# Small experts of a token pipeline: first layer in fp32 on two row tiles, second on two column tiles, one bank each for third layer and sum

## The chip, the cores and the metric

The kernel runs on one core of one Trainium2 chip. The metric is the device time of one execution in microseconds (us). Matmuls run on TensorE (PE in the profile; its weight loads are PEld), the other engines are VectorE (DVE), ScalarE (ACT), GpSimd (POOL) and SyncE (SP), which issues the DMAs.

## What is computed

The whole kernel is a tokenizer, a Mamba block, a mixture of small experts, an attention block and a mixture of wide experts over 64 sequences of 248 steps with 64 features. The change is in the small experts alone. Every step goes through a shared network and four experts, and the two best experts are added with their gate weights (the weights come from an earlier stage):

```python
B, A = (1024, 8); IN, OUT = (64, 64); SH1, SH2 = (64, 128); EH1, EH2 = (128, 64); E, TOPK = (4, 2)
def _shared_mlp(x, W1, b1, W2, b2, W3, b3):
    h = jax.nn.relu(x @ W1 + b1)
    h = jax.nn.relu(h @ W2 + b2)
    return h @ W3 + b3
def _experts_mlp(x, eW1, eb1, eW2, eb2, eW3, eb3):
    h = jax.nn.relu(jnp.einsum('baf,efh->ebah', x, eW1) + eb1[:, None, None, :])
    h = jax.nn.relu(jnp.einsum('ebah,ehg->ebag', h, eW2) + eb2[:, None, None, :])
    o = jnp.einsum('ebag,ego->ebao', h, eW3) + eb3[:, None, None, :]
    return jnp.moveaxis(o, 0, -1)
```

The output is the shared network's result, plus the weighted experts, plus the stage's input (the residual).

## The kernel before

`small_experts` works on 31 chunks of four steps of all 64 sequences on two halves of the partitions. The transposed input xT of a chunk has 128 partitions (two steps of 64 features, one in partitions 0 to 63, the other in 64 to 127) and 256 columns. A chunk is five units: unit 0 is the shared network, units 1 to 4 the experts. A unit has three layers:

- `one(j)` on TensorE writes a bank a_ps (two, in turn). The shared network takes one fp32 matmul with block-diagonal weights w1s. An expert takes three bf16 matmuls for each of the two steps: `Split` cuts the chunk into bf16 parts of fp32 accuracy (four ScalarE copies in `act_high`, two VectorE subtractions in `dve_rest`, three ScalarE copies in `act_middle`, two VectorE subtractions in `dve_low`), `SplitWeights.prepare` does the same to the weights once, with seven VectorE operations, and `product` multiplies. `relu_one` on ScalarE then reads 512 columns at once.
- `two(j)` is two fp32 matmuls of 256 columns into a bank b_ps (two, in turn). For an expert the weights of step a are padded with zeros to 128 outputs, and the two matmuls add up in one bank. `relu_two` is on VectorE.
- `three(j)` of an expert is two fp32 matmuls of 128 columns into y_ps (two banks, in turn); `weigh(j)` on VectorE multiplies by the gate weights, and `add_up` on GpSimd adds to acc. `three(0)` writes the gate-weighted biases (17 rows of contraction) and the shared third layer into acc_ps (one bank for each of two slots); `finish` on VectorE adds acc_ps and acc into new, which is stored.

An fp32 matmul stands in the profile as two passes, each a weight load and a MATMUL instruction. The order on each engine is written by hand in a list that `pipeline` runs through once a chunk, with each step's lag: lag 1 is the chunk under way, lag 0 the next one. On TensorE it is

```python
order = [(1, one(2)), (1, two(1)), (1, three(0)), (1, one(3)), (1, two(2)), (1, three(1)),
         (1, one(4)), (1, two(3)), (1, three(2)), (0, one(0)), (1, two(4)), (1, three(3)),
         (0, one(1)), (0, two(0)), (1, three(4))]
```

and on VectorE the end of the list is relu_two(0) of the next chunk, weigh(4), finish. `wait_two_back` holds the re-use of the a and b buffers until the unit two back is done, `wait_two_experts_back` does so for y_ps, and `wait_reuse` for the slot's acc_ps. Before the loop SP waits for seven memsets of VectorE, issues 25 weight loads, and only then the loads of the chunks.

Of the kernel before, what the change touches and what calls it, by code (L numbers as in the profile page):

```python
# [11 lines left out]
P = 128  # L12
# [160 lines left out]
def number(t, s):  # L173
    return t * SLOTS + s
# [1446 lines left out]
def small_experts(nc, io, h_in, h_out, xT, weights, ident):  # L1621
# [3 lines left out]
    with Scope(nc, "moe1") as sc:  # L1625
        slots = range(SLOTS)
        x = Split(sc, xT)
# [4 lines left out]
        w1 = SplitWeights(sc, "w1", E * P)  # L1632
        w2 = [sc.sb(f"w2{a}", [P, E, P]) for a in range(2)]
# [9 lines left out]
        a_ps, b_ps, y_ps = ([sc.bank(f"{n}{r}") for r in range(2)] for n in ("a_ps", "b_ps", "y_ps"))  # L1643
        acc_ps = [sc.bank(f"acc_ps{s}") for s in slots]
# [4 lines left out]
        one_done, one_ready, two_done, two_ready, three_done, weighed, added = (  # L1649
            sc.sem(n) for n in ("one_done", "one_ready", "two_done", "two_ready", "three_done", "weighed", "added"))  # L1650
        rows_turned, rows_kept, wT_ready, new_ready = (
            sc.sem(n) for n in ("rows_turned", "rows_kept", "wT_ready", "new_ready"))
        LOADS = 16 * (7 * 2 + 3 + 2 * LC)
# [13 lines left out]

        def wait_two_experts_back(eng, done, t, s, j):
            if not (is_job(t, s, 0) and j < 3):
                eng.wait_ge(done, expert(t, s, j) - 1)  # L1670

        with nc.Block() as block:
            @block.sync
            def _(sp):
                sp.wait_ge(zeroed, 7)
# [3 lines left out]
                for a in range(2):  # L1679
                    rows = slice(a * D, (a + 1) * D)  # L1680
                    put(w1.full[rows, :].rearrange("f (e h) -> f e h", e=E), io["eW1"].rearrange("e f h -> f e h"))
                    put(w1s[rows, rows], io["sW1"])
                    put(w2s[a][rows, :], io["sW2"])
                    put(b1s[rows, :], io["sb1"].rearrange("(p a) -> p a", a=1))
                    put(w2[a][:, :, rows], io["eW2"].rearrange("e h g -> h e g"))
                    put(w3[rows, :, rows], io["eW3"].rearrange("e g o -> g e o"))
                    put(b2[rows, :], io["eb2"].rearrange("e g -> g e"), slow=True)
# [20 lines left out]
            def _(pe):  # L1708
                turn_weights(pe, None, weights, ROW, y_ps, wT_all, ident, rows_turned, rows_kept)()
                pe.wait_ge(weights_in, LOADS)  # L1710
                pe.wait_ge(w1.done, 7)
                pe.wait_ge(rows_kept, -(-CHUNKS * P // 512))

                def one(j):
                    def step(t, s):
                        if j == 0:
                            x.pe_wait(pe, t, s)
                        wait_two_back(pe, one_ready, t, s, j)
                        bank = a_ps[(s + j) % 2]
                        if j == 0:  # L1720
                            last = pe.matmul(bank[:, 0:COLS], w1s[:, :], x.chunk(t, s), start=True, stop=True)
                        else:
                            for a in range(2):
                                last = w1.product(pe, bank[:, a * COLS:(a + 1) * COLS], x, s, a,
                                                  slice((j - 1) * P, j * P))
# [3 lines left out]
                def two(j):  # L1729
                    def step(t, s):  # L1730
# [3 lines left out]
                        for a in range(2):  # L1734
# [3 lines left out]
                            else:  # L1738
                                last = pe.matmul(b_ps[r][:, 0:COLS], w2[a][:, j - 1, :], a_sb[r][:, a, :],
                                                 start=(a == 0), stop=(a == 1))  # L1740
# [3 lines left out]
                def three(j):  # L1744
                    def step(t, s):
                        pe.wait_ge(two_ready, unit(t, s, j) + 1)
                        mine = b_sb[(s + j) % 2]
                        if j == 0:

                            pe.wait_ge(wT_ready, number(t, s) + 1)  # L1750
                            wait_reuse(pe, new_ready, t, s)
                            pe.matmul(acc_ps[s][:, 0:LC * D], wT[s][:, :], b3[:, :], start=True, stop=False,
                                      skip_group_check=True)
                            for r in range(LC):
                                at = (r // 2) * P
                                last = pe.matmul(acc_ps[s][:, r * D:(r + 1) * D], mine[:, r % 2, at:at + P], w3s[:, :],
                                                 start=False, stop=(r == LC - 1), skip_group_check=True)
                        else:
                            wait_two_experts_back(pe, weighed, t, s, j)
                            for q in range(LC // 2):  # L1760
                                last = pe.matmul(y_ps[j % 2][:, q * P:(q + 1) * P], mine[:, 0, q * P:(q + 1) * P],
# [10 lines left out]
            def _(act):  # L1772
                turn_weights(None, act, weights, ROW, y_ps, wT_all, ident, rows_turned, rows_kept)()
                act.wait_ge(weights_in, LOADS)

                def relu_one(*nets):
                    def step(t, s):
                        for j in nets:
# [3 lines left out]
                            cols = COLS if j == 0 else 2 * COLS  # L1782
                            act.activation(a_sb[r][:, :, :].rearrange("p a c -> p (a c)")[:, 0:cols],
                                           a_ps[r][:, 0:cols], ACT.Relu,
                                           bias=b1s[:, :] if j == 0 else b1[:, j - 1:j]).then_inc(one_ready, 1)
                    return step

                def high(t, s):

                    wait_reuse(act, one_done, t, s, per=NETS)  # L1790
                    x.act_high(act, t, s)

                def middle(t, s):
                    x.act_middle(act, t, s)
# [6 lines left out]
                pipeline(act, CHUNKS, SLOTS, [(0, high), (1, relu_one(2)), (1, keep_row), (0, middle), (1, relu_one(3, 4)),  # L1801
# [3 lines left out]
            def _(dve):  # L1805
                for tile in (w1s, w2s[0], w2s[1]):
                    dve.memset(tile[:, :], 0.0).then_inc(zeroed, 1)
                for tile in (w2[0], w2[1], w3):
                    dve.memset(tile[:, :, :], 0.0).then_inc(zeroed, 1)
                dve.memset(b3[:, :], 0.0).then_inc(zeroed, 1)  # L1810
                dve.wait_ge(weights_in, LOADS)
                w1.prepare(dve)
# [12 lines left out]
                def weigh(j):  # L1825
                    def step(t, s):
# [3 lines left out]
                        dve.tensor_tensor(wy[j % 2][:, :, :], y_ps[j % 2][:, 0:LC * D].rearrange("p (r d) -> p r d", d=D),  # L1830
# [3 lines left out]
                def finish(t, s):  # L1834
# [4 lines left out]
                    dve.tensor_tensor(new[s][:, :, :], acc_ps[s][:, 0:LC * D].rearrange("p (r d) -> p r d", d=D),  # L1839
                                      acc[s][:, :, :], ALU.add).then_inc(new_ready, 1)  # L1840

                def rest(t, s):
                    x.dve_rest(dve, t, s)

# [723 lines left out]
```

## Time and profile before

| | before |
|---|---|
| time, median of 3 runs | 4331.56 us (4331.38 to 4335.94) |
| profiled execution: its time | 4339.35 us |
| profiled execution: its span | 4337.5 us |
| PE busy | 3379.6 us (78%) |
| DVE busy | 3258.9 us (75%) |
| ACT busy | 1803.6 us (42%) |
| POOL busy | 2379.3 us (55%) |
| mean granted TensorE clock | 0.894 of full |

A profile is of one execution, slightly longer than the median run. Line numbers (L1739) are those of the kernel before. Times in the trace count from the span's start. The stage that the change touches runs from 2635 to 3033 us of the span, between two barriers of all engines. In a timeline a row gives the start, the time from there to the end of the last instruction in it, the engine, the line, what is written and read, the shape (contraction*outputs for TensorE, then the moving operand), the count, and in brackets how long the engine had been idle and what ended that. A matmul's own duration includes its way through the array, so the next one starts before it ends: what a step costs TensorE is read from one start to the next.

### The profile page before, as it was taken

What the parts mean: (1) busy time and instruction counts of PE and PEld (TensorE: products, weight loads), DVE (VectorE), ACT (ScalarE), POOL (GpSimd) and SP (SyncE); (2) the same over time, 40 slices, a digit from 0 to 9 for tenths busy, and PEclk for the clock granted to TensorE, in tenths of its full rate; (3) what the DMA queues carried; (4) which work ended last, traced back from release to release, by engine and by line L of the source; (5) the groups of instructions that cost most, each with busy time, mean ns of one, the idle gap of its engine ahead of it and who ended that gap; (6) DMA issues with size and microseconds to landing.
All of it is one profiled execution on the core that took longest, in us unless ns stands there. A gap on an engine that the chain in (4) does not pass through costs nothing. (4 is left out here: it accounts for less than half of the span.)

```text
span 4337.5 us, 64117 instructions
## 1 busy us (share of the span) xinstructions
PE 3379.6 (78%) x17158; PEld 2067.1 (48%) x17158; DVE 3258.9 (75%) x4545; ACT 1803.6 (42%) x3223; POOL 2379.3 (55%) x1525
## 2 busy tenths in 40 slices
PE   7767875677777677777675866998798984999999
PEld 3433332233233233222233755777576773666666
DVE  5659997999999999999995775555454437555555
ACT  1217674444444444444442333554222333444443
POOL 5526666888998989989985751222221003222222
PEclk9878887988998999999997767999899995999999
DMA  1213335555655555556552220000000112322222
GB/s 56 59 53 127 146 132 190 191 194 189 211 191 192 196 194 198 202 190 198 190 194 64 82 65 20 22 22 21 20 16 14 36 35 61 68 67 64 62 61 51
DMA packets 201502, 471.09 MB, mean 109 GB/s; under 512 B 54760, under 2 KB 117336, under 8 KB 193240
## 3 DMA queue, kind: packets, MB, share of 16 engines
q1 hardware_dynamic: 201432, 470.23, 33.8%
q8 instruction: 34, 0.56, 0.1%
q14 instruction: 36, 0.29, 0.0%
HBM read 390.40 MB, written 79.74 MB: 108 GB/s over the span
## 5 line engine op out<-in xcount | busy, mean ns | idle before, releaser
L1056 POOL TENSOR_TENSOR scan.part<-scan.state,scan.bc 128x992 f32<-128x992 f32 x512 | 1158.6, 2288 | 166.2 <-DVE scan.state L1004 88.9
L890 PE MATMUL scan.y_ps<-scan.part,keep.ident 128*128 128x496 f32 x2048 | 970.6, 611 | 268.0 <-POOL scan.part L1056 267.8
L943 ACT ACTIVATE scan.decay_ps<-scan.ins,scan.a_neg 128x494 f32<-128x494 f32 x1024 | 689.9, 676 | 870.0 <-DVE scan.state L1004 870.0
L1004 DVE TENSOR_TENSOR_SCAN scan.state<-scan.decay_ps,scan.drive 128x496 f32<-128x496 f32 x832 | 929.7, 1166 | 0.0
L890 PEld LDWEIGHTS scan.y_ps<-scan.part,keep.ident 128*128 128x128 f32 x2048 | 373.6, 196 | 842.8 <-POOL scan.part L1056 525.2
L987 DVE TENSOR_TENSOR scan.drive<-scan.dtu_ps,scan.bc 128x992 f32<-128x992 f32 x416 | 483.6, 1163 | 7.1 <-ACT scan.dtu_ps L935 7.1
L2492 POOL TENSOR_TENSOR moe2.accT<-moe2.accT,moe2.wy 128x256 f32<-128x256 f32 x217 | 160.5, 740 | 526.0 <-DVE moe2.wy L2453 526.0
L2443 DVE TENSOR_SCALAR moe2.hid<-moe2.hid_ps,moe2.b 128x512 f32<-128x512 f32 x248 | 186.2, 751 | 201.8 <-PE moe2.hid_ps L1617 199.9
L2410 ACT ACTIVATE moe2.hid<-moe2.hid_ps,moe2.b 128x512 f32<-128x512 f32 x248 | 170.4, 687 | 365.5 <-PE moe2.hid_ps L1617 365.5
L1617 PE MATMUL moe2.hid_ps<-moe2.x_top,moe2.w_high 128*128 128x256 bf16 x992 | 273.5, 276 | 18.8 <-DVE moe2.x_low L1581 18.8
L913 PE MATMUL scan.y_ps<-scan.ins,scan.d_diag 128*128 128x496 f32 x128 | 114.5, 1049 | 212.2 <-DVE scan.gated L1011 189.0
L1617 PE MATMUL moe2.hid_ps<-moe2.x_top,moe2.w_middle 128*128 128x256 bf16 x992 | 271.4, 274 | 0.0
L1617 PE MATMUL moe2.hid_ps<-moe2.x_low,moe2.w_low 128*128 128x256 bf16 x992 | 271.3, 274 | 0.0
L2371 PE MATMUL moe2.y_ps<-moe2.hid,moe2.w 128*64 128x256 f32 x1984 | 268.7, 392 | 0.0
L1046 POOL TENSOR_TENSOR scan.pdrive<-scan.dtu,scan.bc 128x992 f32<-128x992 f32 x96 | 219.7, 2289 | 0.0
L1004 DVE TENSOR_TENSOR_SCAN scan.state<-scan.decay_ps,scan.pdrive 128x496 f32<-128x496 f32 x192 | 216.6, 1168 | 0.0
L325 PE MATMUL tok.taps_ps<-tok.xt,tok.w 128*128 128x506 f32 (+1 forms) x320 | 173.1, 695 | 10.9 <-DMA tok.knobs<-tok_alpha 10.7
L749 POOL TENSOR_TENSOR min.lost<-min.expo,min.back 128x496 f32<-128x496 f32 x64 | 92.4, 1462 | 153.0 <-DVE min.back L737 153.0
L913 PEld LDWEIGHTS scan.y_ps<-scan.ins,scan.d_diag 128*128 128x128 f32 x128 | 36.5, 314 | 269.2 <-issue 263.9
L2371 PEld LDWEIGHTS moe2.y_ps<-moe2.hid,moe2.w 128*64 128x64 f32 x1984 | 120.4, 136 | 88.1 <-issue 52.1
L2254 POOL TENSOR_TENSOR attend.oldb<-attend.old,attend.bo 128x256 f32<-128x256 f32 x31 | 22.5, 726 | 246.6 <-DMA attend.old<-h 246.6
L1617 PEld LDWEIGHTS moe2.hid_ps<-moe2.x_top,moe2.w_high 128*128 128x128 bf16 x992 | 96.9, 98 | 110.9 <-issue 102.1
(309 smaller groups left out, 6592.8 us busy)
## 6 DMA issues: line engine op xcount, KB each, us to landing
scan.bc<-rates SPq DMA_DIRECT2D x512, 496.0 KB, 4.3
scan.ins<-spill SPq DMA_DIRECT2D x32, 1488.0 KB, 7.9
spill<-min.kept SPq DMA_DIRECT2D x32, 992.0 KB, 3.8
moe2.gates<-spread SPq DMA_DIRECT2D x62, 512.0 KB, 6.2
spill<-min.steps SPq DMA_DIRECT2D x32, 496.0 KB
tok.xt<-xT SPq DMA_DIRECT2D x16, 512.0 KB, 8.5
tokens<-tok.h SPq DMA_DIRECT2D x16, 248.0 KB
tokens<-tok.xn SPq DMA_DIRECT2D x16, 248.0 KB
```

The source lines that it names most:

```text
L325: last = pe.matmul(taps_ps[a][:, :].rearrange("p (b t) -> p b t", b=2)[:, :, 0:steps], w[:, j, :], xt[s][:, 2 * a:2 * a + 2, j:j + steps], ...
L890: last = pe.matmul(y_ps[k][:, 0:PAIR], ident[:, :], part[n % DEPTH][:, k, :], start=False, stop=(n == STATES - 1))
L943: act.activation(decay[k][:, :, 1:L], dt[:, :, 1:L], ACT.Exp, scale=a_neg[:, k, n:n + 1]).then_inc(decay_ready, 1)
L987: dve.tensor_tensor(drive[n % DEPTH][:, :, :], dtu_ps[:, :, 0:PAIR], over_tiles(bc[n % RING][:, 0, :], KH), ALU.mult).then_inc(driven, 1)
L1004: dve.tensor_tensor_scan(state[n % DEPTH][:, k, :], decay_ps[k][:, 0:PAIR], source[:, k, :], 0.0, ALU.mult, ALU.add).then_inc(scanned, 1)
L1046: pool.tensor_tensor(pdrive[at % 2][:, :, :], dtu[s][:, :, :], over_tiles(bc[n % RING][:, 0, :], KH), ALU.mult).then_inc(pool_driven, 1)
L1056: pool.tensor_tensor(part[n % DEPTH][:, :, :], state[n % DEPTH][:, :, :], over_tiles(bc[n % RING][:, 1, :], KH), ALU.mult).then_inc(parted, 1)
L1617: last = pe.matmul(out, w[:, cols], part[s][a][:, :], start=(n == 0), stop=(n == 2))
L2371: last = pe.matmul(y_ps[e % 2][a * D:(a + 1) * D, 0:COLS], w2[:, e, k, :], hid[e % 2][k][:, a, :], start=(k == 0), stop=(k == KE - 1))
L2410: act.activation(hid[e % 2][0][:, :, :].rearrange("p a c -> p (a c)"), hid_ps[e % 2][0][:, :], ACT.Relu, bias=b1[:, e, 0:1]).then_inc(hid_ ...
L2443: dve.tensor_scalar(hid[e % 2][1][:, :, :].rearrange("p a c -> p (a c)"), hid_ps[e % 2][1][:, :], b1[:, e, 1:2], 0.0, ALU.add, ALU.max).th ...
L2492: pool.tensor_tensor(accT[s][:, :], accT[s][:, :], wy[(s + e) % 2][:, :], ALU.add).then_inc(added, 1)
```

## The change

The expert's first layer is done in fp32 straight from a copy `now` of the chunk: step a's matmul uses weight rows and data of partitions 64a to 64a+63 and writes a bank of its own, so a_ps has four banks. The expert's second layer has unpadded weights of 64 outputs, and step a's matmul writes partitions 64a to 64a+63 of b_ps, with no sum of two. To stay within eight banks y_ps and acc_ps have one each: an expert's `three` waits until the previous expert has been weighed, and `three(0)` until the previous chunk has been finished. All splitting is gone from ScalarE, VectorE and the start; `relu_one` has two ACTIVATEs of 256 columns. A `sem_inc` on TensorE stands before each `one`. There are five memsets and 24 weight loads. The order lists lose the splitting steps and are otherwise as they were.

```diff
-        x = Split(sc, xT)
+        now = [sc.sb(f"now{s}", [P, COLS]) for s in slots]
+        rows = [slice(a * D, (a + 1) * D) for a in range(2)]
...
-        w1 = SplitWeights(sc, "w1", E * P)
-        w2 = [sc.sb(f"w2{a}", [P, E, P]) for a in range(2)]
+        w1 = sc.sb("w1", [P, E * P])
+        w2 = sc.sb("w2", [P, E, D])
...
-        a_ps, b_ps, y_ps = ([sc.bank(f"{n}{r}") for r in range(2)] for n in ("a_ps", "b_ps", "y_ps"))
-        acc_ps = [sc.bank(f"acc_ps{s}") for s in slots]
+        a_ps = [[sc.bank(f"a_ps{r}{a}") for a in range(2)] for r in range(2)]
+        b_ps = [sc.bank(f"b_ps{r}") for r in range(2)]
+        y_ps, acc_ps = sc.bank("y_ps"), sc.bank("acc_ps")
+        now_ready, seen = sc.sem("now_ready"), sc.sem("seen")
...
-        LOADS = 16 * (7 * 2 + 3 + 2 * LC)
+        LOADS = 16 * (6 * 2 + 4 + 2 * LC)
...
+
+        def wait_expert_back(eng, done, t, s, j):
+            if not (is_job(t, s, 0) and j < 2):
+                eng.wait_ge(done, expert(t, s, j))
...
-                sp.wait_ge(zeroed, 7)
+                sp.wait_ge(zeroed, 5)
...
+                put(w2[:, :, :], io["eW2"].rearrange("e h g -> h e g"))
...
-                turn_weights(pe, None, weights, ROW, y_ps, wT_all, ident, rows_turned, rows_kept)()
+                turn_weights(pe, None, weights, ROW, b_ps, wT_all, ident, rows_turned, rows_kept)()
...
-                pe.wait_ge(w1.done, 7)
...
                 def one(j):
                     def step(t, s):
                         if j == 0:
-                            x.pe_wait(pe, t, s)
+                            pe.wait_ge(now_ready, number(t, s) + 1)
                         wait_two_back(pe, one_ready, t, s, j)
-                        bank = a_ps[(s + j) % 2]
+                        banks = a_ps[(s + j) % 2]
+
+                        pe.sem_inc(seen, 1)
                         if j == 0:
-                            last = pe.matmul(bank[:, 0:COLS], w1s[:, :], x.chunk(t, s), start=True, stop=True)
+                            last = pe.matmul(banks[0][:, 0:COLS], w1s[:, :], now[s][:, :], start=True, stop=True)
                         else:
                             for a in range(2):
-                                last = w1.product(pe, bank[:, a * COLS:(a + 1) * COLS], x, s, a,
-                                                  slice((j - 1) * P, j * P))
+                                last = pe.matmul(banks[a][:, 0:COLS], w1[rows[a], (j - 1) * P:j * P],
+                                                 now[s][rows[a], :], start=True, stop=True, skip_group_check=True)
                         last.then_inc(one_done, 1)
                     return step
...
@@ -1736,8 +1745,8 @@
                                 last = pe.matmul(b_ps[r][:, a * COLS:(a + 1) * COLS], w2s[a][:, :], a_sb[r][:, 0, :],
                                                  start=True, stop=True)
                             else:
-                                last = pe.matmul(b_ps[r][:, 0:COLS], w2[a][:, j - 1, :], a_sb[r][:, a, :],
-                                                 start=(a == 0), stop=(a == 1))
+                                last = pe.matmul(b_ps[r][rows[a], 0:COLS], w2[:, j - 1, :], a_sb[r][:, a, :],
+                                                 start=True, stop=True)
...
@@ -1748,17 +1757,18 @@
                         if j == 0:
 
                             pe.wait_ge(wT_ready, number(t, s) + 1)
-                            wait_reuse(pe, new_ready, t, s)
-                            pe.matmul(acc_ps[s][:, 0:LC * D], wT[s][:, :], b3[:, :], start=True, stop=False,
+                            if not is_job(t, s, 0):
+                                pe.wait_ge(new_ready, number(t, s))
+                            pe.matmul(acc_ps[:, 0:LC * D], wT[s][:, :], b3[:, :], start=True, stop=False,
...
                                 at = (r // 2) * P
-                                last = pe.matmul(acc_ps[s][:, r * D:(r + 1) * D], mine[:, r % 2, at:at + P], w3s[:, :],
+                                last = pe.matmul(acc_ps[:, r * D:(r + 1) * D], mine[:, r % 2, at:at + P], w3s[:, :],
                                                  start=False, stop=(r == LC - 1), skip_group_check=True)
                         else:
-                            wait_two_experts_back(pe, weighed, t, s, j)
+                            wait_expert_back(pe, weighed, t, s, j)
                             for q in range(LC // 2):
-                                last = pe.matmul(y_ps[j % 2][:, q * P:(q + 1) * P], mine[:, 0, q * P:(q + 1) * P],
+                                last = pe.matmul(y_ps[:, q * P:(q + 1) * P], mine[:, 0, q * P:(q + 1) * P],
                                                  w3[:, j - 1, :], start=True, stop=True)
...
@@ -1779,37 +1789,33 @@
                             r = (s + j) % 2
                             act.wait_ge(one_done, unit(t, s, j) + 1)
                             wait_two_back(act, two_done, t, s, j)
-                            cols = COLS if j == 0 else 2 * COLS
-                            act.activation(a_sb[r][:, :, :].rearrange("p a c -> p (a c)")[:, 0:cols],
-                                           a_ps[r][:, 0:cols], ACT.Relu,
-                                           bias=b1s[:, :] if j == 0 else b1[:, j - 1:j]).then_inc(one_ready, 1)
+                            for a in range(1 if j == 0 else 2):
+                                last = act.activation(a_sb[r][:, a, :], a_ps[r][a][:, 0:COLS], ACT.Relu,
+                                                      bias=b1s[:, :] if j == 0 else b1[:, j - 1:j])
+                            last.then_inc(one_ready, 1)
...
-                def high(t, s):
+                def keep_now(t, s):
 
                     wait_reuse(act, one_done, t, s, per=NETS)
-                    x.act_high(act, t, s)
-
-                def middle(t, s):
-                    x.act_middle(act, t, s)
+                    act.activation(now[s][:, :], xT[:, bass.ds(number(t, s) * COLS, COLS)],
+                                   ACT.Copy).then_inc(now_ready, 1)
...
-                pipeline(act, CHUNKS, SLOTS, [(0, high), (1, relu_one(2)), (1, keep_row), (0, middle), (1, relu_one(3, 4)),
+                pipeline(act, CHUNKS, SLOTS, [(0, keep_now), (1, relu_one(2)), (1, keep_row), (1, relu_one(3, 4)),
                                               (0, relu_one(0, 1))])
...
                 for tile in (w1s, w2s[0], w2s[1]):
                     dve.memset(tile[:, :], 0.0).then_inc(zeroed, 1)
-                for tile in (w2[0], w2[1], w3):
-                    dve.memset(tile[:, :, :], 0.0).then_inc(zeroed, 1)
+                dve.memset(w3[:, :, :], 0.0).then_inc(zeroed, 1)
                 dve.memset(b3[:, :], 0.0).then_inc(zeroed, 1)
                 dve.wait_ge(weights_in, LOADS)
-                w1.prepare(dve)
...
@@ -1827,7 +1833,7 @@
                         dve.wait_ge(three_done, unit(t, s, j) + 1)
                         wait_two_experts_back(dve, added, t, s, j)
                         mine = weights[:, bass.ds(number(t, s), 1), j - 1:LC * E:E].rearrange("p a r -> p (a r)")
-                        dve.tensor_tensor(wy[j % 2][:, :, :], y_ps[j % 2][:, 0:LC * D].rearrange("p (r d) -> p r d", d=D),
+                        dve.tensor_tensor(wy[j % 2][:, :, :], y_ps[:, 0:LC * D].rearrange("p (r d) -> p r d", d=D),
                                           over_features(mine), ALU.mult).then_inc(weighed, 1)
...
-                    dve.tensor_tensor(new[s][:, :, :], acc_ps[s][:, 0:LC * D].rearrange("p (r d) -> p r d", d=D),
+                    dve.tensor_tensor(new[s][:, :, :], acc_ps[:, 0:LC * D].rearrange("p (r d) -> p r d", d=D),
                                       acc[s][:, :, :], ALU.add).then_inc(new_ready, 1)
...
-                def rest(t, s):
-                    x.dve_rest(dve, t, s)
-
-                def low(t, s):
-                    x.dve_low(dve, t, s)
-                pipeline(dve, CHUNKS, SLOTS, [(0, rest), (1, relu_two(1)), (1, relu_two(2)), (1, weigh(1)), (0, low),
+                pipeline(dve, CHUNKS, SLOTS, [(1, relu_two(1)), (1, relu_two(2)), (1, weigh(1)),
                                               (1, relu_two(3)), (1, weigh(2)), (1, relu_two(4)), (1, weigh(3)),
                                               (0, relu_two(0)), (1, weigh(4)), (1, finish)])
```

## Rows read from the trace of the kernel before

**Rows 1.** The page's first line: the span.

```profile
span 4337.5 us, 64117 instructions
```

**Rows 2.** Windows: stretch, length, busy us (count) of the engines, clock, DMA.

```profile
2700.00:3000.00 300.00, 280.45 (x1818) 238.37 (x1818) 165.89 (x352) 156.24 (x329) 72.86 (x100) 1.00 0.09 22
3340.00:3560.00 220.00, 202.89 (x1628) 173.70 (x1628) 87.41 (x146) 86.54 (x205) 19.62 (x27) 0.99 0.13 33
```

**Rows 3.** Instructions of one tile: count, ns (min/median/max), first and last start.

```profile
L1752 PE MATMUL moe1.acc_ps<-moe1.b,moe1.wT x62: 374/412/473, 2665.2 to 3020.4; 17*128 17x256 f32 x62
```

**Rows 4.** Timeline, PE, one chunk of the small experts.

```profile
2800.58 0.69 PE L1721 MATMUL moe1.a_ps<-keep.xT,moe1.w1s 128*128 x2 [0.24 <-issue]
...
2803.07 1.03 PE L1736 MATMUL moe1.b_ps<-moe1.a_sb,moe1.w2s 128*128 128x256 f32 x4
2803.94 0.61 PE L1761 MATMUL moe1.y_ps<-moe1.w,moe1.b_sb 128*128 128x128 f32 x4
2804.39 0.27 PE L1617 MATMUL moe1.a_ps<-moe1.x_top,moe1.w_high 128*128 128x256 bf16 x1
...
2805.04 1.03 PE L1739 MATMUL moe1.b_ps<-moe1.a_sb,moe1.w 128*128 128x256 f32 x4
2806.56 0.67 PE L1752 MATMUL moe1.acc_ps<-moe1.b,moe1.wT 17*128 17x256 f32 x2 [0.49 <-issue]
...
2808.09 0.27 PE L1617 MATMUL moe1.a_ps<-moe1.x_top,moe1.w_high 128*128 128x256 bf16 x1
...
2812.49 0.69 PE L1721 MATMUL moe1.a_ps<-keep.xT,moe1.w1s 128*128 x2 [0.31 <-DVE moe1.x_low L1581]
```

**Rows 5.** Waits from 2700 to 3000: us in total, times, longest.

```profile
PE moe1.acc_ps L1752 <- ACT moe1.wT L1799: 6.2, 12, 0.5
```

**Rows 6.** Timeline, PE, attention stage: full array, row tiles, full array.

```profile
3401.07 0.50 PE L2160 MATMUL attend.o_ps<-attend.v,att.maps 128*128 128x128 f32 x3
3401.50 1.13 PE L2138 MATMUL attend.v_ps<-attend.wv,attend.now 64*128 64x256 f32 x8
3402.47 0.60 PE L2149 MATMUL attend.g_ps<-attend.now,attend.wg 64*128 64x256 f32 x4
3402.99 0.44 PE L2170 MATMUL attend.o_ps<-keep.ident,attend.o 128*128 128x128 f32 x2
```

**Rows 7.** Timeline, PE, wide experts: full array, column tiles, full array.

```profile
4000.98 0.27 PE L1617 MATMUL moe2.hid_ps<-moe2.x_low,moe2.w_low 128*128 128x256 bf16 x1
4001.19 1.08 PE L2371 MATMUL moe2.y_ps<-moe2.hid,moe2.w 128*64 128x256 f32 x8
4002.20 0.28 PE L1617 MATMUL moe2.hid_ps<-moe2.x_top,moe2.w_high 128*128 128x256 bf16 x1
```

**Rows 8.** Timeline, DVE, end of one chunk.

```profile
2804.24 0.75 DVE L1820 TENSOR_SCALAR moe1.b_sb<-moe1.b_ps,moe1.b2s 128x512 f32<-128x512 f32 x1 [0.99 <-PE moe1.b_ps L1736]
2804.90 0.41 DVE L1830 TENSOR_TENSOR moe1.wy<-moe1.y_ps,gate1.weights 128x256 f32<-128x256 f32 x1
2806.25 0.42 DVE L1839 TENSOR_TENSOR moe1.new<-moe1.acc_ps,moe1.acc 128x256 f32<-128x256 f32 x1 [0.93 <-POOL moe1.acc L1862]
```

**Rows 9.** Timeline, POOL, the same chunk's last addition.

```profile
2805.40 0.72 POOL L1862 TENSOR_TENSOR moe1.acc<-moe1.acc,moe1.wy 128x256 f32<-128x256 f32 x1 [1.35 <-DVE moe1.wy L1830]
```

**Rows 10.** Timeline, ACT: a relu of 256 columns, and the copy wT.

```profile
2801.39 0.47 ACT L1783 ACTIVATE moe1.a_sb<-moe1.a_ps,moe1.b1s 128x256 f32<-128x256 f32 x1 [1.64 <-PE moe1.a_ps L1721]
...
2806.16 0.29 ACT L1799 ACTIVATE moe1.wT<-moe1.wT_all 17x128 f32 x1
```

**Rows 11.** Start of the stage: timeline of DVE, ACT and PE.

```profile
2635.74 1.57 DVE L1809 MEMSET moe1.w<- 128x512 f32 x3
...
2651.77 0.42 ACT L1560 ACTIVATE moe1.x_top<-keep.xT 64x256 bf16<-64x256 f32 x1 [9.60 <-DMA moe1.b<-sb]
...
2658.64 1.19 PE L1721 MATMUL moe1.a_ps<-keep.xT,moe1.w1s 128*128 128x256 f32 x2 [16.98 <-DVE moe1.x_low L1581]
```

**Rows 12.** One tile's weight loads as SP issues them: ns min/median/max.

```profile
L1678 SPq DMA_DIRECT2D moe1.w_full<-eW x2: 617/636/655, 2637.6 to 2642.2; - x2
```

More of the change, by code:

```diff
@@ L1648, in small_experts @@
         stored = [sc.sem(f"stored{s}") for s in slots]
-        one_done, one_ready, two_done, two_ready, three_done, weighed, added = (
-            sc.sem(n) for n in ("one_done", "one_ready", "two_done", "two_ready", "three_done", "weighed", "added"))
+        one_ready, two_done, two_ready, three_done, weighed, added = (
+            sc.sem(n) for n in ("one_ready", "two_done", "two_ready", "three_done", "weighed", "added"))
+        one_done = sc.sem("one_done")
         rows_turned, rows_kept, wT_ready, new_ready = (
             sc.sem(n) for n in ("rows_turned", "rows_kept", "wT_ready", "new_ready"))
-        LOADS = 16 * (7 * 2 + 3 + 2 * LC)
+        LOADS = 16 * (6 * 2 + 4 + 2 * LC)
         def unit(t, s, j):
@@ L1679, in _ @@
                 for a in range(2):
[L1680 to L1687, printed above, removed]
+                    mine = rows[a]
+                    put(w1[mine, :].rearrange("f (e h) -> f e h", e=E), io["eW1"].rearrange("e f h -> f e h"))
+                    put(w1s[mine, mine], io["sW1"])
+                    put(w2s[a][mine, :], io["sW2"])
+                    put(b1s[mine, :], io["sb1"].rearrange("(p a) -> p a", a=1))
+                    put(w3[mine, :, mine], io["eW3"].rearrange("e g o -> g e o"))
+                    put(b2[mine, :], io["eb2"].rearrange("e g -> g e"), slow=True)
+                put(w2[:, :, :], io["eW2"].rearrange("e h g -> h e g"))
                 put(w3s[:, :], io["sW3"])
@@ L1772, in _ @@
             def _(act):
-                turn_weights(None, act, weights, ROW, y_ps, wT_all, ident, rows_turned, rows_kept)()
+                turn_weights(None, act, weights, ROW, b_ps, wT_all, ident, rows_turned, rows_kept)()
                 act.wait_ge(weights_in, LOADS)
```

## The prediction

> **What bounds the kernel now.** I read the views from the whole to the chunk. The page's first line gives the span, 4337.5 us [rows 1]; the profiled execution took 4339.35 us, 7.8 us over the median of 4331.56. The windows of the stage that changes come next: from 2700 to 3000 us TensorE is busy 280.45 of 300 us, VectorE 166, ScalarE 156 and GpSimd 73, at the full clock of 2.4 GHz [rows 2]. So the stage goes by TensorE, and a saving on VectorE or ScalarE counts only where TensorE waits for it. The tile view of acc_ps gives the pace: its bias matmul runs once a chunk, first at 2665.2 and last at 3020.4, so 30 periods take 355.2 us, 11.84 us each [rows 3]. The timeline of one chunk then shows what a step costs TensorE, read from one start to the next [rows 4]: a two(j) 2803.94 - 2803.07 = 0.87 us (four passes of 0.217), a three(j) 0.45, an expert's one(j) 0.65 (six bf16 matmuls of 0.109), and three(0) from its bias matmul on 2808.09 - 2806.56 = 1.53. TensorE loses time at two places. Before three(0), two(1) has issued its four passes by 2805.04 + 0.87 = 2805.91, and the bias matmul starts at 2806.56, 0.65 later: 0.1 of it is a change of array mode (below), 0.55 a wait. The waits view puts it to the copy wT [rows 5], which ends at 2806.16 + 0.29 = 2806.45 behind a full ScalarE queue [rows 10]. Before one(0) it idles some 0.3 for the last bf16 part x_low [rows 4].
>
> **The two tiled layers.** An expert's first layer is now two fp32 matmuls that use half the rows each. The attention stage does just that: v_ps has eight passes of form 64*128 with 256 columns, and the next group starts 0.97 us later [rows 6]. One after the other they would take 8 x 0.217 = 1.74, so the two halves run side by side, 0.217 a pair of passes. Column halves run side by side too: eight passes of form 128*64 in moe2.y_ps, and the next group starts 1.01 us later [rows 7]. So a first layer takes 0.43 of bare time instead of 0.65, a second layer 0.43 instead of 0.87.
>
> **The changes of mode.** This is not free, since one, two and three now alternate between row halves, column halves and the full array. Full to rows: of the o_ps group at 3401.07 the third pass of 0.11 is issued by 3401.40, v_ps starts at 3401.50, so 0.10 late; and v_ps takes 0.97 - 0.87 = 0.10 more inside, since the second pass waits for weights that could not be loaded ahead [rows 6]. That is 0.20. Rows to full: g_ps is issued by 3402.47 + 0.43 = 3402.90, the next starts at 3402.99: 0.09, and some 0.05 inside a step of 128 columns, as in three(0), or 0.10 inside one of 256. Full to columns: 4000.98 + 0.11 = 4001.09, start 4001.19, 0.10 late [rows 7]; of the 1.01 - 0.87 = 0.14 behind it I give 0.10 to the exit, as after the rows, and 0.04 to the second pass, whose load has half the outputs. So 0.14 for the entry into columns and 0.10 for the exit, with again 0.05 inside the fp32 step that follows. Rows to columns directly, in three places a chunk, is in no row of before. Its lower bound is the 0.09 of any exit [rows 6], its upper one both halves of the dearest change and an exit, 0.30; I take 0.14, from the entry into column mode, because entries cost by the load that follows them. The rule that speaks against this change is in the Trainium skill, TensorEngine Tiling (Array Packing), Key Properties: changing the tiling mode drains the TensorE. The rows agree, and show how much: a pass of g_ps lasts 0.38 and its successor starts about 0.31 after it instead of 0.22.
>
> **TensorE in the new period.** From the bias matmul to the end of the next chunk's two(0): three(0) 1.53; one(3), one(4) and one(1) 3 x (0.43 + 0.20) = 1.89; two(2), two(3) and two(4) 3 x (0.43 + 0.14) = 1.71; three(1), three(2) and three(3) 3 x (0.45 + 0.14) = 1.77; one(0) 0.43; two(0) 0.87 + 0.19. Sum 8.39. Then come three(4) 0.45, one(2) 0.63, two(1) 0.57 and a change of mode 0.10: 10.14 in all, against 11.84.
>
> **What is late next.** Of this 1.7 us most is not to be had, because acc_ps is one bank now: three(0) waits until finish of the chunk before has read it. The chain that ends there starts at two(0), since relu_two(0) stands ahead of weigh(4) and finish on VectorE. In the chunk shown two(0) is issued by 2803.94; relu_two(0) starts at 2804.24, weigh(4) at 2804.90, the last addition at 2805.40, finish at 2806.25, and it ends at 2806.67 [rows 8, 9]: 2.73 us. Add 0.11 from a release to the matmul, as from wT's end 2806.45 to 2806.56: 2.84. TensorE itself needs only 0.45 + 0.63 + 0.57 + 0.10 = 1.75 there, so it waits 1.1 us, twice what it waits there now. Nothing on this chain gets shorter: the operations, their sizes and their order are the same. Queued behind this wait on TensorE are one(3) and all after it; behind finish on VectorE only relu_two(1), which three(1) needs 2.8 us later. The period is 8.39 + 2.84 = 11.23, 0.61 less than 11.84, and over 30 periods 18.3 us less.
>
> **The other waits.** y_ps is one bank: three(2) waits for weigh(1), three(3) for weigh(2). VectorE starts relu_two 0.30 after the second layer is issued, and the one of 512 columns hands over after 0.66 (2804.24 to 2804.90); an expert's has 256, so weigh starts by 0.96, or 0.30 after three(j) is issued (0.59 + 0.30 = 0.89), ends 0.41 later, and TensorE could go on at 0.96 + 0.41 + 0.11 = 1.48 after two(2) or two(3) [rows 4, 8]. It comes to three(2) after three(1), one(4) and two(3), 0.59 + 0.63 + 0.57 = 1.79, and to three(3) after three(2), one(0) and two(4), 0.59 + 0.43 + 0.57 = 1.59. Both are covered, the second by little. ScalarE's relu_one is two ACTIVATEs of 0.47 [rows 10], 0.95 at most. A relu starts 0.28 after its layer is issued (2800.58 + 0.43 + 0.10 inside = 2801.11, start 2801.39), so TensorE could go on at 0.28 + 0.95 + 0.11 = 1.34, and two(3) comes 0.57 + 0.59 + 0.63 = 1.79 after one(3). wT follows relu_one(2): two(0)'s end + 0.45 + 0.63 + 0.28 + 0.95 + 0.29 = 2.60, just ahead of finish's 2.73; it costs nothing as long as finish is the later, and the splits that fill ScalarE today are gone. keep_now, one copy, runs a chunk ahead. The sem_inc on TensorE's sequencer: at least nothing, since the sequencer runs ahead of the array, at most 0.1 a place behind a wait; I take zero.
>
> **Start and end.** The first matmul waits for the weights, then for their seven splitting steps and the chunk's own: the load lands at 2651.77 and the matmul starts at 2658.64 [rows 11], 6.87 us. In its place stand one copy of 0.42 and the release of 0.11: 6.3 saved. Two of the three big memsets go, 2/3 of 1.57 = 1.05, and one load of 0.64 [rows 11, 12], which the SP queue passes straight on: 1.7. Together 8.0. The first units run at 1.2 GHz (a pair of passes lasts 1.19 there and 0.69 later [rows 4, 11]), where shorter products save twice as much: 0.5 more, an estimate for the units before the first bias matmul. At the end no next chunk fills the gaps between two(4), three(3) and three(4), so these wait for the single bank y_ps: 0.3 lost, also an estimate. Sum: -18.3 - 8.0 - 0.5 + 0.3 = -26.5 us. The profiled execution would go from 4339.35 to 4312.9, the median from 4331.6 to 4305.
>
> **The rivals.** (1) Slower: a change of mode costs more than I read. Ten of them lie between the bias matmul and two(0)'s end, where nothing absorbs them (three more lie under the wait). At 26.5 / 30 / 10 = 0.09 us more for each the gain is gone. If each drained a whole pass (0.38 - 0.22 = 0.16) and then waited for a fp32 load of 0.19, it would be 0.35 instead of 0.16, 1.9 us a chunk, and 4362 us. [rows 6, 7] speak against it, the direct step from rows to columns has no row; dearer alone, to its bound of 0.30, its two places in the chain give 30 x 2 x 0.16 = 10 us, 4315. (2) The halves don't run side by side here, so the change doesn't do what it says: six products in the chain by 0.43, 2.6 us a chunk, 4383. The same forms do so in two other stages. (3) The single y_ps binds: weigh queues behind a relu_two that started late, and TensorE waits 0.25 at three(2) and at three(3), 15 us, 4320; the 0.11 of cover at three(3) speaks for it, the free VectorE against. (4) The sum's bank doesn't bind, and TensorE runs through in 10.14: 30 x 1.1 = 33 us less, 4272; against it stands the chain of [rows 8, 9]. (5) The waits of 1.1 us let the clock fall to 1.2 GHz; at half speed 8.39 becomes about 15, some 200 us more. The attention stage, with row halves and waits as long, shows 0.99 [rows 2].
>
> **How the numbers follow.** Forecast 0.70; rivals (1) 0.10, (2) 0.03, (3) 0.10, (4) 0.05, (5) 0.02. The range goes from 4288, half way to rival (4) and what 0.05 less for each change of mode would give (15 us), to 4322, which takes in (3) and the dear step from rows to columns. A measurement tells about 0.2%, 8.7 us, from no change. Faster by more than that: the forecast but for 0.01, (3), (4) and 0.01 of (1), 0.85; within it: 0.05, of the forecast and of (1); slower: the rest, 0.10.
>
> **What would show it.** The first matmul of the stage at about 2650.6; 11.2 us from bias matmul to bias matmul; 1.1 us of idle before it, ended by moe1.new; 64*128 and 128*64 passes in pairs; 0.63 and 0.57 from one to two and from two to three. A period near 10.1 or a bias matmul released by wT makes the chain wrong; a period over 11.8 the price of the modes.

## The result, and the profile after

| | before | after |
|---|---|---|
| time, median of 11 runs | 4332.63 us (4327.1 to 4337.79) | 4343.05 us (4332.54 to 4350.15) |
| ratio after / before, 95% interval | | 1.0021 [1.0011, 1.0030] |
| profiled execution: span | 4337.5 us | 4339.2 us |
| small experts, first to last instruction | 394.4 us (2635.2 to 3029.6) | 406.1 us (2625.1 to 3031.2) |

The change makes the kernel 0.2% slower, 10.4 us, where 26.5 us less was forecast. The stage itself took 11.7 us more, which fits the medians; the spans differ by less only because unchanged stages ahead of it happened to run 10 us shorter in the one profiled execution. The pace of the stage, in the tile view (count, ns, first and last start), answers to [rows 3]:

```profile
L1762 PE MATMUL moe1.acc_ps<-moe1.b,moe1.wT x62: 374/412/450, 2647.3 to 3020.3; 17*128 17x256 f32 x62
```

373.0 us for 30 periods, 12.43 us each, against 11.84 before and 11.23 forecast. TensorE's steps, though, cost nearly what the prediction says. The timeline of TensorE shows part of a chunk, and beside it VectorE's end of it, which answers to [rows 8]:

```profile
2800.25 0.70 PE L1733 MATMUL moe1.a_ps<-moe1.now,moe1.w 64*128 64x256 f32 x4
2800.89 0.65 PE L1748 MATMUL moe1.b_ps<-moe1.a_sb,moe1.w 128*64 128x256 f32 x4
2801.47 0.71 PE L1771 MATMUL moe1.y_ps<-moe1.w,moe1.b_sb 128*128 128x128 f32 x4
2802.02 0.60 PE L1730 MATMUL moe1.a_ps<-moe1.now,moe1.w1s 128*128 128x256 f32 x2
...
2805.37 0.61 PE L1771 MATMUL moe1.y_ps<-moe1.w,moe1.b_sb 128*128 128x128 f32 x4
2805.91 0.70 PE L1733 MATMUL moe1.a_ps<-moe1.now,moe1.w 64*128 64x256 f32 x4
2806.54 0.65 PE L1748 MATMUL moe1.b_ps<-moe1.a_sb,moe1.w 128*64 128x256 f32 x4
2808.25 0.66 PE L1762 MATMUL moe1.acc_ps<-moe1.b,moe1.wT 17*128 17x256 f32 x2 [1.06 <-DVE moe1.new L1845]
```

```profile
2805.66 0.75 DVE L1826 TENSOR_SCALAR moe1.b_sb<-moe1.b_ps,moe1.b2s 128x512 f32<-128x512 f32 x1 [1.17 <-PE moe1.b_ps L1745]
2806.33 0.42 DVE L1836 TENSOR_TENSOR moe1.wy<-moe1.y_ps,gate1.weights 128x256 f32<-128x256 f32 x1
2807.68 0.42 DVE L1845 TENSOR_TENSOR moe1.new<-moe1.acc_ps,moe1.acc 128x256 f32<-128x256 f32 x1 [0.93 <-POOL moe1.acc L1863]
```

From a first layer to the second is 0.64 us (forecast 0.63), from there to the third 0.58 (0.57), and the bias matmul waits 1.06 us (1.1) for finish, which ended at 2808.10. From two(0)'s last pass issued, 2805.37, that is 2.73, as before. Then comes what the forecast lacks. Timeline and windows of the next microseconds (windows: stretch, its length, busy time and count of PE, PEld, DVE, ACT and POOL, granted clock, DMA share, GB/s):

```profile
2809.88 0.91 PE L1733 MATMUL moe1.a_ps<-moe1.now,moe1.w 64*128 64x256 f32 x4
2810.71 1.12 PE L1748 MATMUL moe1.b_ps<-moe1.a_sb,moe1.w 128*64 128x256 f32 x4
2811.76 1.22 PE L1771 MATMUL moe1.y_ps<-moe1.w,moe1.b_sb 128*128 128x128 f32 x4
...
2821.25 0.67 PE L1762 MATMUL moe1.acc_ps<-moe1.b,moe1.wT 17*128 17x256 f32 x2 [1.05 <-DVE moe1.new L1845]
```

```profile
2802.00:2806.80 4.80, 4.80 (x30) 3.01 (x30) 2.48 (x6) 1.68 (x5) 1.46 (x2) 1.00 0.00 1
2806.80:2810.20 3.40, 2.34 (x17) 1.56 (x14) 0.91 (x2) 0.95 (x3) 0.72 (x1) 1.00 0.14 33
2810.25:2813.65 3.40, 3.40 (x16) 1.73 (x12) 0.90 (x2) 0.84 (x2) 0.00 (x0) 0.50 0.15 40
2813.70:2821.00 7.30, 6.50 (x42) 3.74 (x38) 3.22 (x7) 3.48 (x9) 2.92 (x4) 1.00 0.00 0
```

Two microseconds after the wait's end the granted clock falls from 2.4 to 1.2 GHz and comes back 3.4 us later: a second layer then lasts 1.05 from start to start instead of 0.58. A period with such a stretch takes 2821.25 - 2808.25 = 13.00 us; one without takes 11.3 to 11.5. Of the 30 periods 18 have one (one of them twice as long, 6.8 us, in a period of 14.35). Over the whole stage the mean granted clock shows it, 0.91 here against 1.00 in [rows 2]:

```profile
2700.00:3000.00 300.00, 274.67 (x1540) 163.42 (x1538) 112.12 (x241) 103.65 (x264) 69.77 (x96) 0.91 0.08 21
```

The start of the stage went as forecast. The stage's first instruction is at 2625.09, and this timeline answers to [rows 11]:

```profile
2639.94 0.42 ACT L1801 ACTIVATE moe1.now<-keep.xT 128x256 f32<-128x256 f32 x1 [8.14 <-DMA moe1.b<-sb]
2640.58 0.50 PEld L1730 LDWEIGHTS moe1.a_ps<-moe1.now,moe1.w1s 128*128 128x128 f32 x2 [9.70 <-issue]
2640.61 1.19 PE L1730 MATMUL moe1.a_ps<-moe1.now,moe1.w1s 128*128 128x256 f32 x2 [9.45 <-ACT moe1.now L1801]
```

From the stage's first instruction to the first product it is 15.5 us, against 23.5 (2635.15 to 2658.64): 8.0 less. The account of the stage, each bias matmul counted by its first pass: start -8.0, first chunk up to its bias matmul +0.2, 30 periods 372.7 - 355.0 = +17.7, the tail (11.3 against 9.5, with one more slow stretch) +1.7; in all +11.7, after rounding.

### The profile page after: what moved, and what is told of

It is laid out like the page before. It is cut to its first block and busy times, and to the rows that moved or that the text cites. A ratio compares the mean times of both kernels' runs of the same rounds, so it can differ in the third digit from the quotient of the medians.

```text
span 4339.2 us, 63314 instructions
## 1 busy us (share of the span) xinstructions
PE 3385.7 (78%) x16910; PEld 1979.8 (46%) x16910; DVE 3191.6 (74%) x4412; ACT 1743.2 (40%) x3161; POOL 2381.5 (55%) x1525
## 5 line engine op out<-in xcount | busy, mean ns | idle before, releaser
L1793 ACT ACTIVATE moe1.a_sb<-moe1.a_ps,moe1.b 128x256 f32<-128x256 f32 x248 | 104.1, 471 | 222.0 <-PE moe1.a_ps L1733 222.0
L325 PE MATMUL tok.taps_ps<-tok.xt,tok.w 128*128 128x506 f32 (+1 forms) x320 | 175.1, 703 | 11.5 <-DMA tok.knobs<-tok_alpha 10.6
L1826 DVE TENSOR_SCALAR moe1.b_sb<-moe1.b_ps,moe1.b 128x256 f32<-128x256 f32 x124 | 59.8, 483 | 140.7 <-PE moe1.b_ps L1748 138.6
```

The costliest lines, as they stand in the source:

```text
L325: last = pe.matmul(taps_ps[a][:, :].rearrange("p (b t) -> p b t", b=2)[:, :, 0:steps], w[:, j, :], xt[s][:, 2 * a:2 * a + 2, j:j + steps], ...
```

## The experiments

Theory A: TensorE's wait once a chunk lets the clock fall. Rival B: the tiled products do it, since they use half of the array each. Kernel 3 is the kernel of experiment 3, and so on. Each median is compared with the kernel before run beside it on the same chip, which took 4331.43 us beside kernels 1, 2, 3 and 5, 4337.28 beside 4, 6, 7 and 8, and 4338.18 beside 9 to 11. The expectations give times as they would be where the kernel before takes 4331 to 4332, so some 6 us are to be added to those of 4 and 6 to 8. Counts of slow stretches, waits and periods are those of the one profiled execution of each kernel.

**1. Both waits away, tiles kept** (acc_double_row_first). Lines that only follow from the change of banks are left out.

```diff
-        b_ps = [sc.bank(f"b_ps{r}") for r in range(2)]
-        y_ps, acc_ps = sc.bank("y_ps"), sc.bank("acc_ps")
+        b_ps = [sc.bank("b_ps")] * 2
+        y_ps = sc.bank("y_ps")
+        acc_ps = [sc.bank(f"acc_ps{s}") for s in slots]
...
-                        wait_two_back(pe, two_ready, t, s, j)
+                        if not is_job(t, s, 0) or j:
+                            pe.wait_ge(two_ready, unit(t, s, j))
...
-                pipeline(act, CHUNKS, SLOTS, [(0, keep_now), (1, relu_one(2)), (1, keep_row), (1, relu_one(3, 4)),
+                pipeline(act, CHUNKS, SLOTS, [(0, keep_now), (1, keep_row), (1, relu_one(2)), (1, relu_one(3, 4)),
```

> The changed kernel with both waits ahead of the shared third layer taken away: acc_ps has two banks again (b_ps gives one, and each second layer waits until the one before has been read), and the copy wT stands ahead of relu_one(2) on ScalarE. The tiles stay. Theory A, it is TensorE's wait of 1.1 us once a chunk that lets the clock fall: granted clock 1.00 through the stage, a period of 10.2 to 10.5 us (the 10.14 of the prediction) in place of 12.4, about 60 us less than the changed kernel, 4280. Theory B, it is the tiled products themselves, which use half of the array each: the clock still falls to 0.5 in stretches, the period is over 11, the time over 4305.

Measured: 4278.56 us, ratio 0.9880 [0.9863, 0.9896]. Its tile view and windows:

```profile
L1763 PE MATMUL moe1.acc_ps<-moe1.b,moe1.wT x62: 374/426/478, 2649.1 to 2961.5; 17*128 17x256 f32 x62
```

```profile
2700.00:2950.00 250.00, 250.00 (x1540) 152.36 (x1540) 112.41 (x242) 103.54 (x264) 69.64 (x96) 1.00 0.10 25
```

TensorE is never idle, the clock stays at 1.00, all 30 periods take 10.4 us. With the same tiles and no wait it doesn't fall, so the tiles alone are not the cause, which refutes B as stated.

**2. Two banks for the sum, but wT late** (acc_double): kernel 1 without the last pair of lines.

> The same two banks for acc_ps and one for b_ps, but the copy wT left behind relu_one(2). TensorE then waits for wT, some 0.75 us a chunk instead of 1.06. Theory A, if 0.75 is short enough: clock 1.00, period about 11.0, 4300. Theory A, if it is too long still: clock as in the changed kernel, period 12 or more. Theory B: the clock falls as in the changed kernel, however long the wait is, 4325 or more.

Measured: 4310.61 us, ratio 0.9952 [0.9935, 0.9968]. TensorE waits 0.57 and 0.68 us in turn ahead of the bias matmul. A row of its timeline, and its windows:

```profile
2800.93 0.69 PE L1763 MATMUL moe1.acc_ps<-moe1.b,moe1.wT 17*128 17x256 f32 x2 [0.68 <-ACT moe1.wT L1808]
```

```profile
2700.00:2950.00 250.00, 236.91 (x1396) 142.42 (x1396) 101.93 (x218) 94.11 (x240) 63.21 (x87) 0.96 0.09 23
```

The clock falls in 7 of 30 periods (12.5 us or more instead of 11.1): fewer than with 1.06 us of wait. That is none of the three outcomes; that a shorter wait beside the same tiles brings fewer falls fits A and not B.

**3. The wait filled with idle work** (fill). The two extra matmuls' result is read by nobody.

```diff
                         if j == 0:
+                            pe.wait_ge(one_ready, unit(t, s, 3) - 1)
+                            for _ in range(2):
+                                pe.matmul(a_ps[(s + 3) % 2][0][:, 0:COLS], w2s[0][:, :], w1[:, 0:COLS], start=True,
+                                          stop=True, skip_group_check=True)
                             pe.wait_ge(wT_ready, number(t, s) + 1)
```

> The changed kernel with two idle fp32 matmuls of 128 rows, 128 outputs and 256 columns ahead of the wait for the sum's bank (0.87 us of TensorE work whose result nobody reads, into a bank that the next first layer overwrites). The banks and all waits stay; only the idle time is filled. Theory A: clock 1.00, all periods as the changed kernel's at full clock, 11.3 to 11.5 us, 30 us less than the changed kernel, about 4313, although work was added. Theory B: the clock falls as before, 4343 or more.

Measured: 4311.19 us, ratio 0.9955 [0.9939, 0.9972]. Timeline and windows:

```profile
2809.24 0.65 PE L1748 MATMUL moe1.b_ps<-moe1.a_sb,moe1.w 128*64 128x256 f32 x4
2809.82 1.13 PE L1760 MATMUL moe1.a_ps<-moe1.w,moe1.w2s 128*128 128x256 f32 x4
2810.95 0.67 PE L1765 MATMUL moe1.acc_ps<-moe1.b,moe1.wT 17*128 17x256 f32 x2
```

```profile
2700.00:2950.00 250.00, 250.00 (x1482) 152.40 (x1479) 102.22 (x219) 94.19 (x240) 63.96 (x88) 1.00 0.09 23
```

Banks, waits and order are those of the changed kernel, but for one wait that holds the borrowed bank until it has been read. Against the changed kernel 31 us go, from 10.4 over the kernel before to 20.2 under it, because TensorE does useless work where it stood idle. All periods take 11.4 to 11.5 us. This is the forecast's kernel with the clock held up; 6.3 us of the forecast's 26.5 are still missing.

**4. Half of the filling** (fill_one): `range(1)` in place of `range(2)`.

> The changed kernel with one idle fp32 matmul of 256 columns (0.43 us) ahead of the wait instead of two; some 0.6 us of wait is left. If the clock goes by how much TensorE stands idle beside tiled products, it falls in some chunks, in fewer than the changed kernel's two of three, as it did with 0.66 us of wait for wT: between 4312 and 4335. If only a wait of some least length does it: clock 1.00, 4312.

Measured: 4318.69 us, ratio 0.9956 [0.9939, 0.9973], the same gain as with two, which is the second outcome. 0.43 us of wait is left, not 0.6, and the clock stays at 1.00 through all periods (the profiled execution is the fastest of four, 4312.97 us):

```profile
2700.00:2950.00 250.00, 240.61 (x1440) 144.41 (x1436) 101.86 (x218) 93.85 (x240) 63.84 (x88) 1.00 0.09 23
```

**5. The single bank without tiles** (before_one_acc).

```diff
-        acc_ps = [sc.bank(f"acc_ps{s}") for s in slots]
+        acc_ps = [sc.bank("acc_ps")] * 2
...
-                            wait_reuse(pe, new_ready, t, s)
+                            if not is_job(t, s, 0):
+                                pe.wait_ge(new_ready, number(t, s))
```

> The kernel before with a single bank for acc_ps and the wait for the chunk before, nothing else. No tiles. The wait of 0.55 us ahead of the bias matmul becomes about 0.85 (2.84 less 0.45, 0.65, 0.87 and 0.1 in the units of the prediction). Theory A: the clock may fall in some chunks, if 0.85 is long enough, and the time rises by 9 us without that and by 30 or more with it. Theory B: the clock stays at 1.00, the time is 9 us over the kernel before, 4341.

Measured: 4337.36 us, ratio 1.0012 [1.0002, 1.0021], 6 us over the kernel before. The wait is 0.75 us, not 0.85:

```profile
2804.16 0.67 PE L1753 MATMUL moe1.acc_ps<-moe1.b,moe1.wT 17*128 17x256 f32 x2 [0.75 <-DVE moe1.new L1840]
```

```profile
2700.00:2950.00 250.00, 228.47 (x1480) 194.14 (x1479) 136.28 (x289) 127.72 (x268) 60.71 (x84) 1.00 0.08 21
```

A wait of 0.75 us beside untiled products leaves the clock at 1.00, where 0.57 and 0.68 beside tiled ones did not. This run alone doesn't tell A from B.

**6. A wait of 1 us without tiles** (before_long_wait): kernel 5 and a VectorE addition whose result nobody reads.

```diff
                     dve.wait_ge(three_done, unit(t, s, 0) + 1)
+                    dve.tensor_tensor(idle[:, :, :], acc[s][:, :, :], acc[s][:, :, :], ALU.add)
```

> The kernel before with one bank for acc_ps, and one idle VectorE addition (256 columns, result unread) ahead of the one that frees it: TensorE waits about 1.1 us a chunk ahead of the bias matmul, as in the changed kernel, but no product is tiled. Theory A1, the wait alone lets the clock fall: granted clock below 1.00 in the stage, and stretches at 0.5 as in the changed kernel, 4365 or more. Theory A2, it takes the wait and the tiled products together: clock 1.00, the period of the single-bank kernel (12.15) plus 0.36, and 4348.

Measured: 4363.25 us, ratio 1.0061 [1.0044, 1.0078]. Its waits (engine and line, what it waited for, us in total, times, longest) and windows:

```profile
PE moe1.acc_ps L1754 <- DVE moe1.new L1842: 22.7, 23, 1.0
```

```profile
2700.00:2950.00 250.00, 225.89 (x1412) 191.31 (x1411) 136.34 (x294) 121.13 (x254) 57.58 (x80) 0.97 0.08 21
```

The clock falls in 7 of 30 periods with no product tiled: a wait of 1 us does it alone. That is A1 in kind, though smaller, 26 us over the kernel before where A1 had some 34 or more. With nearly the same wait and the tiles the clock fell in 18. So both enter, the wait and the tiled products around it; in what way the tiles enter no run here shows.

**7. and 8. One kind of tile alone.** rows_only is the changed kernel with the padded second layer of before; before_cols is the kernel before with

```diff
-                                last = pe.matmul(b_ps[r][:, 0:COLS], w2[a][:, j - 1, :], a_sb[r][:, a, :],
-                                                 start=(a == 0), stop=(a == 1))
+                                last = pe.matmul(b_ps[r][a * D:(a + 1) * D, 0:COLS], w2[:, j - 1, :], a_sb[r][:, a, :],
+                                                 start=True, stop=True)
```

> The changed kernel with the second layer as it was: two fp32 matmuls padded to 128 outputs that add up in one bank (0.87 us), so only row tiles are left; one bank each for y_ps and acc_ps stays. By the prediction's prices an expert costs 0.34 us more of TensorE, the period at full clock is 11.4 + 3 x 0.34 = 12.4, and the wait for the sum's bank falls to about 0.65 us. If the clock then stays at 1.00: about the changed kernel's time, 4343. If it falls still: 4365 or more.

> The kernel before with the second layer in two column tiles, nothing else but its weights (two memsets and one load fewer): bf16 first layer, two banks each for third layer and sum. A second layer costs 0.43 + 0.14 + 0.10 = 0.67 us of TensorE instead of 0.87, 0.8 us a chunk less. If the splits on ScalarE and VectorE hide it no longer, part comes back as a wait for wT or x_low. Clock 1.00 expected; between 4308 (all of it, and 1.7 us at the start) and 4331 (none).

Measured: rows_only 4358.43 us, 1.0046 [1.0032, 1.0060], 21 us over the kernel before and so between its two outcomes: 0.58 us of wait a chunk, 11 of 30 periods with a slow stretch, 12.1 us without and 13.7 with. The profiled execution took 4352.73 us. Its rows:

```profile
2815.61 0.67 PE L1762 MATMUL moe1.acc_ps<-moe1.b,moe1.wT 17*128 17x256 f32 x2 [0.58 <-DVE moe1.new L1846]
```

```profile
2700.00:2950.00 250.00, 238.96 (x1255) 176.21 (x1256) 90.96 (x195) 84.00 (x214) 55.99 (x78) 0.95 0.08 21
```

before_cols took 4342.28 us, 1.0010 [1.0001, 1.0020], where clock 1.00 and a time between no change and 23 us less were expected: 0.8 us of wait for wT, 12 of 30 periods with a slow stretch, 11.7 us without one. It is the plainest case: some 0.14 us a chunk are won at full clock (0.8 were expected), and more than that is lost to the clock. Its rows:

```profile
2815.41 0.69 PE L1752 MATMUL moe1.acc_ps<-moe1.b,moe1.wT 17*128 17x256 f32 x2 [0.80 <-ACT moe1.wT L1799]
```

```profile
2700.00:2950.00 250.00, 229.85 (x1468) 153.97 (x1468) 134.76 (x284) 126.01 (x266) 59.28 (x83) 0.93 0.08 21
```

**9. to 11. The wait for wT alone, and the best kernel again.** In before_row_first and before_cols_row_first the copy is moved, in the kernel before and in kernel 8:

```diff
-                pipeline(act, CHUNKS, SLOTS, [(0, high), (1, relu_one(2)), (1, keep_row), (0, middle), (1, relu_one(3, 4)),
+                pipeline(act, CHUNKS, SLOTS, [(0, high), (1, keep_row), (1, relu_one(2)), (0, middle), (1, relu_one(3, 4)),
```

> The kernel before with the copy wT ahead of relu_one(2) on ScalarE, nothing else: the wait of 0.55 us for it ahead of the bias matmul goes. Nothing is tiled. The period falls from 11.84 to about 11.3, clock 1.00, 16 us less: 4320. If another wait takes its place (x_low ahead of the shared first layer), less of it.

> The same edit on the kernel with only the second layer in column tiles. If it was the wait for wT of up to 0.8 us beside the tiles that let the clock fall there: clock 1.00, a period of 11.3 less 0.8, or 10.5, and 40 us less than the kernel before, 4295; then nearly all that the best kernel so far has over this one is its start of 8 us. If the clock falls with column tiles whatever is waited for: stretches at 0.5 still, 4305 or more.

> The changed kernel with two banks for acc_ps, one for b_ps, and wT first, again, beside the two kernels above on the same chip: clock 1.00 in the stage, period 10.4, about 53 us under the kernel before, 1.2%.

Measured, in this order: before_row_first 4320.41 us, 0.9960 [0.9946, 0.9974], period 11.3 to 11.4 at clock 1.00; before_cols_row_first 4311.29 us, 0.9942 [0.9925, 0.9958], period 11.1 to 11.2 at clock 1.00, not the expected 10.5; and best_again 4284.66 us, 0.9877 [0.9860, 0.9893], period 10.4. Of best_again's 53.5 us under the kernel before, 17.8 are had in before_row_first by moving the copy alone. In before_cols_row_first TensorE has other waits:

```profile
PE moe1.a_ps L1721 <- DVE moe1.x_low L1581: 9.1, 25, 0.4
PE moe1.acc_ps L1752 <- issue: 2.8, 14, 0.2
PE moe1.acc_ps L1752 <- ACT moe1.wT L1799: 2.8, 12, 0.2
```

That is 0.57 us a chunk, against 0.27 in before_row_first. Without their waits the two periods are 10.6 and 11.1 us: the column tiles saved 0.5 us of TensorE a chunk and not 0.8, and the rest of the miss is waits. But the clock holds with column tiles once the wait of 0.8 us has become two of 0.2 and 0.4, which again is A:

```profile
2700.00:2950.00 250.00, 237.06 (x1614) 161.10 (x1613) 148.00 (x314) 137.14 (x294) 65.57 (x90) 1.00 0.09 23
```

## Why the prediction was wrong, point by point

- **The prices of tiles and of mode changes** held nearly: 0.64 and 0.58 us against 0.63 and 0.57. The direct step from rows to columns, in no row of before, is part of the first and comes out near the value taken, 0.14, far from the bound of 0.30. But small shortfalls add up. Kernel 1, where TensorE never waits, has a period of 10.40 against the 10.14 worked out, which is 0.02 us for each of the thirteen changes; the changed kernel takes 8.60 (11.48 - 2.88) against 8.39 from the bias matmul to the end of two(0). At full clock the period is 11.3 to 11.5, not 11.23, some 7 us in the stage. This is about what kernel 3 lacks of the forecast gain.
- **The chain that frees acc_ps** held: 2.73 us from two(0) to finish's end, 1.06 us of wait. Rival (4) left out what binds next: it gave 1.1 us a chunk to the bank alone, but with two banks for the sum the period at full clock goes only from 11.48 to 11.1, since TensorE then waits for wT (kernel 2). The copy has to be moved ahead as well for 10.40 (kernel 1).
- **y_ps** never bound in the steady state: in the waits of TensorE from 2700 to 3000 us only the one for moe1.new stands. The start brought the 8.0 us. The first chunk was 0.2 longer instead of 0.5 shorter, and the tail cost +1.7 instead of +0.3, with one slow stretch in it.
- **The step that failed** is that the clock was carried over from before as 1.00. It was weighed as rival (5) with a chance of 0.02, as a fall for good that costs 200 us. What came is a fall for 3.4 us at a time in 18 of 30 chunks, about 1.5 us each (13.0 against 11.5), some 29 us in the stage: more than the whole forecast gain. The evidence cited against it was misread. The attention stage has row tiles, but its waits are not "as long": from 3340 to 3560 us of the kernel before there are 28, the longest 0.7 us.

```profile
PE attend.o_ps L2160 <- DVE attend.gated L2234: 17.1, 28, 0.7
```

The small experts before stood at 1.00 with 0.5 and 0.3 us of idle time a chunk, and kernel 5 shows that 0.75 is borne without tiles. No row that the prediction cites shows a wait of 1.06 us, with tiles or without. The Trainium skill describes in TensorE: Matmul & The Clock Gate, HAM oscillation, a kernel that waits for a DMA after every short burst of matmuls and falls back to half the clock each time; its waits are put at some 3 to 5 us, after about 2 us of matmuls. The rows of 2806.80 to 2813.65 above show such a swing after a wait of only 1.06 us, and here the measurement decides.

- **The range** had no room for a fall of the clock: 4343 lies 21 us above its upper end.

What stays open is why 18 chunks have a slow stretch and 12 do not, in the same loop. The patterns are regular: in the changed kernel two slow periods are mostly followed by one at full clock, in kernel 6 mostly every fourth is slow, in kernel 7 they come in runs of five and six. No run here was made to explain them. So the number of slow periods is no plain measure of the wait: kernel 7 has 11 with 0.58 us, kernel 2 has 7 with 0.57 and 0.68.

## What to carry to other kernels

When a change makes TensorE's work shorter and leaves it waiting, read the granted clock as a part of the price: here 1.06 us of wait in 11.5 us cost another 1 us a period through the clock. Take a bank from a buffer with time to spare: one bank taken from b_ps instead of acc_ps and one copy moved ahead in its queue turned 0.2% slower into 1.2% faster than before. If such a wait can't be removed, work that nobody needs may pay, as kernel 3 shows. To put such work there is also a cheap test for this cause.

## What the runs showed of the hardware that was not expected

The clock fell to 1.2 GHz right after a stretch in which TensorE had been busy 2.34 of 3.40 us, and 4.80 of 4.80 us before that. A wait of 0.75 us a chunk without tiles left the clock alone (kernel 5), one of 1.0 us did not (kernel 6). With tiles, waits of 0.57 to 0.68 us came with a fall in some chunks (kernels 2 and 7), one of 0.43 us with none (kernel 4). Such waits and some tiles in a stage are not always enough: the attention stage of the kernel before, with row halves in part of its products and waits of 0.6 to 0.7 us every 7.6 us, stood at 1.00 from 3380 to 3560 us. In kernel 3 the idle matmuls take 1.13 us of TensorE a chunk from start to start (2810.95 - 2809.82), and the kernel became 31 us faster by them.
